# Edge softmax of a graph network: the maximum per destination inside each tile instead of after all tiles

**Profiler page.** How to read it: one execution, slowest core, us unless ns; L and a number is a source line. 1 busy time by engine, 2 the same in 40 slices (tenths; PEclk the granted TensorE clock), 3 DMA queues, 4 the chain that set the end, 5 groups by cost and what they waited for, 6 DMA issues and landing times.

```text
span 3021.0 us, 33003 instructions
## 1 busy us (share of the span) xinstructions
PE 2003.0 (66%) x6500; PEld 798.4 (26%) x6501; DVE 2399.9 (79%) x4773; ACT 757.9 (25%) x1167; POOL 1191.9 (39%) x1017
## 2 busy tenths in 40 slices
PE   0001678887887888776678820466629888787797
PEld 0000233333333333332233300222202222222243
DVE  3543899999899999985669969888889988887800
ACT  2211233333333333332223300233300111111212
POOL 4847677777777777765545500000000000000000
PEclk9999999999999999997889965799969999898988
DMA  3334333333333333322211110466610000000000
GB/s 127 135 115 151 55 64 62 64 72 62 63 63 67 61 62 72 63 52 48 46 49 53 58 68 0 135 183 182 185 26 4 1 1 0 0 0 0 0 1 3
DMA packets 198156, 185.25 MB, mean 61 GB/s; under 512 B 142594, under 2 KB 155729, under 8 KB 196938
## 3 DMA queue, kind: packets, MB, share of 16 engines
q1 hardware_dynamic: 156454, 110.06, 14.0%
q0 software_dynamic: 36816, 41.66, 7.7%
q10 hardware_dynamic: 4832, 33.00, 2.7%
HBM read 107.19 MB, written 78.14 MB: 61 GB/s over the span
## 4 chain that ended last, share of the span: by engine, by line
PE 25%; POOL 22%; issue 19%; DMA 16%; DVE 14%; DVEq 2%; ACT 1%; SPq 1%; ACTq 0%; POOLq 0%
POOL h_stage L528 19%; PE quad L785 13%; DMA md<-group_sums 4%; PE quad L823 3%; DMA edge_rows<-h_stage 2%; POOL blk_f L574 2%; PE bank L686 2%; DVE mt L1308 2%; PE bank L753 2%; DMA blk_f<-edge_rows,est_i 2%; DMA h_stage<-in_x,src_ring 2%; DVE em L1236 2%; PE quad L781 1%; DMA wf<-in_L_gnn_b_msg 1%; PE quad L786 1%
## 5 line engine op out<-in xcount | busy, mean ns | idle before, releaser
L528 POOL DMA_INDIRECT h_stage<-in_x,src_ring x784 | 902.8, 1152 | 239.0 <-issue 234.1
L686 PE MATMUL bank<-em,identf 128*128 128x512 f32 x1776 | 917.5, 620 | 89.7 <-ACT spb L929 89.0
L1236 DVE TENSOR_TENSOR em<-quad,blk_f 128x1024 f32<-128x1024 f32 x444 | 526.6, 1217 | 144.6 <-PE quad L676 93.8
L785 PE MATMUL quad<-hot_key,hot_lo 128*128 128x500 bf16 x1260 | 460.5, 401 | 31.3 <-DVE hot_key L1406 1.3
L1406 DVE TENSOR_SCALAR hot_key<-iota_key,key_s 128x500 bf16<-128x500 f16 x1260 | 437.0, 347 | 0.0
L686 PEld LDWEIGHTS bank<-em,identf 128*128 128x128 f32 x1776 | 322.1, 196 | 352.5 <-issue 252.8
L1405 DVE TENSOR_SCALAR hot_lo<-iota_lo,lo_s 128x128 bf16<-128x128 f16 x1260 | 315.6, 250 | 75.9 <-PE quad L785 75.3
L676 PE MATMUL quad<-wst,eft 100*128 100x512 bf16 x888 | 271.8, 411 | 36.3 <-DVE em L1236 36.0
L918 ACT ACTIVATE em<-em 128x1024 f32<-128x1024 f32 x222 | 231.3, 1055 | 158.8 <-DVE em L1281 152.1
L1244 DVE TENSOR_TENSOR em<-em 128x1024 f32<-128x1024 f32 x222 | 270.3, 1218 | 0.0
L1281 DVE TENSOR_TENSOR em<-em,spb 128x1024 f32<-128x1024 f32 x222 | 261.2, 1218 | 0.0
(11 more groups left out here) (265 smaller groups left out, 1801.1 us busy)
## 6 DMA issues: line engine op xcount, KB each, us to landing
md<-group_sums SPq DMA_DIRECT2D x136, 384.0 KB, 3.1
group_sums<-spb SPq DMA_DIRECT2D x111, 384.0 KB
edge_rows<-rows_f ACTq DMA_DIRECT2D x8, 3222.7 KB
h_stage<-in_x,src_ring POOLq DMA_INDIRECT x784
ef_in<-in_edge_attr ACTq DMA_DIRECT2D x8, 781.2 KB
edge_rows<-h_stage SPq DMA_DIRECT2D x97, 64.0 KB, 4.3
fence<-fence_d SPq DMA_DIRECT2D x1, 3840.2 KB, 11.6
blk_f<-edge_rows,est_i POOLq DMA_INDIRECT x97, 3.6
```

The costliest lines, as they stand in the source:

```text
L528: pool.indirect_dma_start(h_stage[:, k, j, :], None, x, bass.IndirectOffsetOnAxis(ap=src_ring[:, c % 2, n % HCH, j:j + 1], axis=0)).then_i ...
L686: mm = pe.matmul(bank[5][:, :], identf[:, :], em[:, b, j, :, :, :].rearrange("p i a o -> p (i a o)"), start=(j == 0), stop=(j == G - 1))
L785: pe.matmul(bank[b % 4][:, 0:CW], hot_lo[:, q, :], hot_key[:, q, :], start=False, stop=False).then_inc(hot_used, 1)
L1236: dve.tensor_tensor(em[:, b, 2 * q:2 * q + 2, :, :, :].rearrange("p j i a o -> p j i (a o)"), quad[:, 2 * q % 4:2 * q % 4 + 2, :].rearrang ...
```

**Old kernel.**

- time, median of 3 runs: 3014.87 us (3011.19 to 3017.92)
- profiled execution: its time, and its span: 3022.87 us, 3021.0 us
- busy in the span: TensorE matmul, VectorE, ScalarE, GpSimd: 66%, 79%, 25%, 39%
- edge loop: first fetch issued, last sums stored (the chain): 313.85 us, 1759.74 us
- 800 to 1200 us (edge loop), 400 us: matmul, VectorE, GpSimd busy: 332.13, 377.19, 307.49 us
- 1780 to 1860 us (scans), 80 us: matmul, VectorE busy: 0.00, 79.89 us
- 1860 to 2250 us (join), 390 us: matmul, VectorE busy: 195.98, 351.69 us

**Task.**

```python
w_m = (efeat @ W_msg + b_msg).reshape(E, in_f, -1)
w_a = (efeat @ W_attn + b_attn).reshape(E, in_f, -1)
h_src = feat[src][:, :, None]
e1, e2 = w_m * h_src, w_a * h_src
seg_max = jax.ops.segment_max(e2, dst, num_segments=N)
ex = jnp.exp(e2 - seg_max[dst])
denom = jax.ops.segment_sum(ex, dst, num_segments=N)
attn = ex / denom[dst]
ft = jax.ops.segment_sum(e1 * attn, dst, num_segments=N)
return ft.sum(axis=1)
```

**Modification.** Every tile finds the maximum of each run of equal destinations inside itself: TensorE turns the group maxima, VectorE scans them forward and backward with a fence at each new run, and TensorE subtracts the run's maximum from the scores in PSUM (scores times identity, plus the turned maximum times minus identity). ScalarE takes the exponential from PSUM. The matmul that summed the slots with the identity now sums with a one-hot of run numbers, so rows are sums per destination. GpSimd scatters them to the node table in DRAM, which is zeroed before; the first and last run of a tile, which neighbours may share, go to a small table and are joined once after the loop. The passes over all maxima and the join of 136 steps are gone; the node sums are loaded in five parts.

```diff
 # GpSimd
+            def scatter(t, b, index):
+                pool.wait_ge(sums_kept, t + 1)
+                pool.nop(nofuse=True)
+                pool.indirect_dma_start(node_sums, bass.IndirectOffsetOnAxis(ap=index, axis=0), spb[:, b, :], None,
+                                        bounds_check=NP - 1, oob_is_err=False).then_inc(spill_out[b], 16)
...
+            pool.wait_ge(zeros_set, 48)
             for t in range(HSTEPS):
                 fetch_early(t + 1)
                 for n in range(blocks_by(t), blocks_by(t + 1)):
                     collect(n)
+                if t >= 4:
+                    scatter(t - 4, (t - 4) % 3, run_row[:, t - 4:t - 3])
 # TensorE
-                mm = pe.matmul(bank[5][:, :], identf[:, :], em[:, b, j, :, :, :].rearrange("p i a o -> p (i a o)"),
+                if j == 0:
+                    pe.wait_ge(run_hot_ready, t + 1)
+                mm = pe.matmul(bank[5][:, :], run_hot[:, b, :], em[:, b, j, :, :, :].rearrange("p i a o -> p (i a o)"),
...
+            def subtract(t, b, q):
+                if q == 0:
+                    pe.wait_ge(run_scanned, 4 * t + 4)
+                if q >= 2:
+                    pe.wait_ge(exp_done, PAIRS * t + q - 1)
+                else:
+                    ge(pe, exp_done, PAIRS * t + q - 1)
+                to = bank[7 - q % 2]
+                pe.matmul(to[:, :].rearrange("p (k o) -> p k o", o=F), identf[:, :], scores(b, 2 * q, 2), start=True, stop=False)
+                for h in range(2):
+                    mm = pe.matmul(to[:, :].rearrange("p (j h c) -> p j h c", j=2, h=2)[:, :, h, :], run_max[:, b, h, :],
+                                   minus_f[:, :].unsqueeze(1).to_broadcast([P, 2, P]), start=False, stop=(h == 1))
+                mm.then_inc(runs_subtracted, 1)
...
-                totals(0, 1, 2)
-                if before >= 1:
-                    turn_max(t - 1, (b + 2) % 3)
-                totals(3)
+                subtracts(0, 1)
                 for j in (4, 5):
                     message(t, b, j)
-                totals(4)
+                totals(4, 5)
                 for j in (6, 7):
                     message(t, b, j)
-                totals(5)
+                subtracts(2)
+                totals(6, 7)
+                subtracts(3)
                 if left >= 2:
                     turn(t + 2, (b + 2) % 3)
-                totals(6)
-                for j in range(4):
-                    if left >= 1:
+                if left >= 1:
+                    for j in (0, 1):
                         message(t + 1, (b + 1) % 3, j)
-                totals(7)
+                turn_max(t, b)
+                if left >= 1:
+                    for j in (2, 3):
+                        message(t + 1, (b + 1) % 3, j)
+                if before >= 1:
+                    for j in range(G // 2):
+                        total(t - 1, (b + 2) % 3, j)
 # ScalarE
+            def exps(t, b, *pairs):
+                for q in pairs:
+                    act.wait_ge(runs_subtracted, PAIRS * t + q + 1)
+                    act.activation(scores(b, 2 * q, 2), bank[7 - q % 2][:, :].rearrange("p (k o) -> p k o", o=F), ACT.Exp).then_inc(exp_done, 1)
 # VectorE
-                for q in range(2):
-                    slots = em[:, b, 4 * q:4 * q + 4, :, 0, :]
-                    dve.tensor_tensor(slots, slots, spb[:, b, 0:C].rearrange("p (i o) -> p i o", i=F).unsqueeze(1)
-                                      .to_broadcast([P, 4, F, F]), ALU.subtract).then_inc(shifted, 1)
+                if isinstance(t, int) and t == 0:
+                    dve.wait_ge(fence_in, 16)
+                dve.wait_ge(max_turned, t + 1)
+                for h in range(2):
+                    dve.nop(nofuse=True)
+                    dve.tensor_tensor_scan(run_max[:, b, h, :], fence[:, 0, bass.ds(t * P, P)], bank[6][:, h * P:(h + 1) * P], 0.0,
+                                           ALU.add, ALU.max).then_inc(run_scanned, 1)
+                for h in range(2):
+                    dve.wait_ge(run_scanned, 4 * t + h + 1)
+                    dve.nop(nofuse=True)
+                    back = run_max[:, b, h, ::-1]
+                    dve.tensor_tensor_scan(back, fence[:, 1, bass.ds(t * P, P)], back, 0.0, ALU.add, ALU.max).then_inc(run_scanned, 1)
 # after the loop (VectorE; TensorE and ScalarE scale the ends, GpSimd scatters them)
+            for k in range(5):
+                dve.wait_ge(node_in[k], 16)
+                pairs = acc[:, 5 * k:5 * k + 5, :].rearrange("p t (i a o) -> p t i a o", i=F, a=2)
...
```

More of the change, by code:

```diff
@@ L41 @@
 SROWS = -(-E // SR)
-STEPS = -(-(T + NT) // 4) * 4
+ENDS = 2 * T
 WIN = 20
@@ L114, in program @@
         counts = sb("counts", [1, 3], I32)
-        step_tile = sb("step_tile", [1, STEPS], I32)
-        step_win = sb("step_win", [1, STEPS], I32)
-        step_own = sb("step_own", [P, STEPS], F32)
+        minus_f = sb("minus_f", [P, P], F32)
+        ends_no = sb("ends_no", [P, ENDS], F32)
+        ends_fence = sb("ends_fence", [P, ENDS + 1], F32)
+        ends_run = sb("ends_run", [P, ENDS], F32)
+        ends_row = sb("ends_row", [1, ENDS], I32)
+        ends_node = sb("ends_node", [T, 2], I32)
+        ends_at = sb("ends_at", [T, 2], F32)
+        x_sb = sb("x_sb", [P, NT, F], F32)
+        x1 = sb("x1", [P, NT, F], F32)
+        st1 = sb("st1", [P, NT], F32)
+        st2 = sb("st2", [P, NT], F32)
         win_iter = sb("win_iter", [1, NW + 1], I32)
@@ L161, in program @@
         carry_b = sb("carry_b", [T, 4], F32, tables)
[L162 to L165, removed]
+        new_run = sb("new_run", [T, P], F32, tables)
+        run_at = sb("run_at", [T, P], F32, tables)
+        run_last = sb("run_last", [T, P], F32, tables)
+        run_node = sb("run_node", [T, P], F32, tables)
+        past_last = sb("past_last", [T, 1], F32, tables)
+        ends_new = sb("ends_new", [P, ENDS], F32, tables)
+        ends_own = sb("ends_own", [P, ENDS], F32, tables)
+        ends_pair = sb("ends_pair", [T, 2], F32, tables)
+        fence_r = sb("fence_r", [T, 2, P], BF16, tables)
         gm = sb("gm", [P, 4, T], F32, tables)
@@ L192, in program @@
         levels = ExitStack()
-        mt = sb("mt", [P, 2, S], F32, levels)
+        fence = sb("fence", [P, 2, S], BF16, levels)
+        est_i = sb("est_i", [P, T + 1], I32, levels)
+        gate = sb("gate", [P, (T + 1) * G], BF16, levels)
+        run_col = sb("run_col", [P, T], F32, levels)
+        run_row = sb("run_row", [P, T], I32, levels)
+        ends_max = sb("ends_max", [P, 2, T, 2], F32, levels)
         level1 = ExitStack()
@@ L199, in program @@
         mx = sb("mx", [P, 2, F, F], F32, level1)
-        spb = sb("spb", [P, 3, 3 * C], F32, level1)
+        gmax = sb("gmax", [P, 3, C], F32, level1)
+        run_max = sb("run_max", [P, 3, 2, P], F32, level1)
+        run_hot = sb("run_hot", [P, 3, P], F32, level1)
+        spb = sb("spb", [P, 3, 2 * C], F32, level1)
         estc = sb("estc", [P, 3], I32, level1)
-        est_i = sb("est_i", [P, T + 1], I32, level1)
-        gate = sb("gate", [P, (T + 1) * G], BF16, level1)
+        nodec = sb("nodec", [P, 3], I32, level1)
         level1.close()
-        scans = ExitStack()
-        fence = sb("fence", [P, S + 1], BF16, scans)
-        scans.close()
         level2 = ExitStack()
[L210 to L216, removed]
+        ends_top = sb("ends_top", [P, 2, T, 2], F32, level2)
+        ends_sums = sb("ends_sums", [T, 2, 2 * C], F32, level2)
+        ends_hot = sb("ends_hot", [T, 2, ENDS], F32, level2)
+        ends_out = sb("ends_out", [T, 2, 2 * C], F32, level2)
+        acc = sb("acc", [P, NT, 2 * C], F32, level2)
+        sum0 = sb("sum0", [P, NT, F], F32, level2)
+        square0 = sb("square0", [P, NT, F], F32, level2)
         level2.close()
         levels.close()
[L220 to L224, removed]
         ginx = ExitStack()
@@ L289, in program @@
+        node_in = [sem(f"node_in{i}") for i in range(5)]
+        ends_spilled = [sem(f"ends_spilled{i}") for i in range(3)]
         ef_ld = [sem(f"ef_ld{i}") for i in range(2)]
@@ new lines, in _ @@
+            sp.dma_start(fence_d.rearrange("a (t p) -> t a p", p=P), fence_r[:, :, :]).then_inc(fence_out, 16)
+            sp.wait_ge(ends_ready, 1)
+            sp.dma_start(ends_owner_d.rearrange("(t a) -> t a", a=2), ends_pair[:, :]).then_inc(ends_out_d, 16)
+            sp.wait_ge(fence_out, 16)
+            sp.dma_start(fence[:, :, :].rearrange("p a s -> p (a s)"),
+                         fence_d.rearrange("(b a) s -> b (a s)", b=1).to_broadcast([P, 2 * S])).then_inc(fence_in, 16)
+            sp.wait_ge(ends_out_d, 16)
@@ L408, in spill @@
+            sp.wait_ge(ends_rows_out, 32)
+            sp.dma_start(ends_at[:, :], ends_run_d.rearrange("(t a) -> t a", a=2)).then_inc(ends_rows_in, 16)
+            with nc.allow_non_contiguous_dma(reason="the node of each row of the joined ends"):
```

(198 more changed lines are left out.)

241 lines of the change are left out of this document (111 added, 130 removed).

**Outcome.** Slower: a run takes 0.83% more time than it did.

The kernel takes 3037.86 us after the change (median of 4 runs, 3036.44 to 3042.55), against 3013.03 us before: a ratio of 1.0083, 95% interval 1.0065 to 1.01. It became slower, by 25 us. The profiled execution took 3038.93 us, with a span of 3037.1 us.

The account below looks back on a forecast made before the run. TensorE was taken to become the limit at 16.3 us a step, 16.9 with stalls. The sum was 3015 + 430 - 403 + 25 = 3067 us; predicted 3065 us, range 2970 to 3185.

Parts of the forecast that it names:

- TensorE becomes the limit of the loop: Edge loop: four subtractions of 1.72 us each add 6.9 us a step, lifting TensorE to 16.3 us.
- No engine is full in the loop before: Edge loop before the change: a step takes 13.2 us, with TensorE's own share about 9.4 us.
- A few stalls, so 16.9 us a step and 430 us more for the loop: Edge loop: stalls lift TensorE's 16.3 us to 16.9; 111 steps grow about 430 us against the 13.0 us average.
- the way to a faster kernel: Edge loop: no stalls at 16.3 us, zeroing hidden behind fetches, growth only 365 us, end about 2975 us; faster 0.25.
- Scatters on GpSimd, which had no price in the forecast: Edge loop: no time given for GpSimd's scatters; only two scatters behind the loop counted, within about 40 us.
- Behind the loop 403 us less: After the loop: 443 us go; joining 240 ends, two scatters and five loads of node sums cost about 40 us.
- Ahead of the loop 25 us more, for zeroing and the fence: Before the loop: fence round trips shorten, but zeroing and loading twice the fence delay the start, 25 us net.

**Why the direction was right and the size was twice too large.**

The main cause of the outcome: subtracting the maximum on TensorE costs three quarters of what the removed passes give back. With the subtraction taken out of the changed kernel, and all else of the change left in, it took 2715.45 us instead of 3037.86, and the loop 1508 us instead of 1832. The passes behind the loop gave back 420 us. Of the 97 us that the subtraction's 323 leave, the other 63 us by which the loop grew, a start that comes 41 us later and a division that ends 9 us later take more than all: 113 us.

- *TensorE becomes the limit of the loop: right.* It was busy 332 us of 400 before and 400 of 400 after, and with the products of the maximum alone left out, which stream for 3.44 us, the step fell by 3.46 us. A subtraction was put at 1.72 us and measured 1.72; the stream of one step was put at 16.3 us and measured 16.25.
- *No engine is full in the loop before: not so, though the sum did not rest on it.* VectorE was busy 377 us of 400. GpSimd was busy 307 and stood for 81 more in gaps of 0.30 us in which it waited for nothing that the profile shows. The average of 13.0 us a step, from which the growth was reckoned, held twelve slow steps of 17 to 29 us; the others took 12.1 us.
- *A few stalls, so 16.9 us a step and 430 us more for the loop: the term that failed.* There are hardly any stalls in the loop. It grew by 386 us: 111 steps of 16.25 us are 1804 us, and mainly the first step, which fills the pipeline, brings it to 1832. The allowance rested on no row. In each step TensorE sums four slots of the tile before while VectorE runs the four scans (0.36 to 0.40 us each, where 0.3 had been put), and the exponentials come in time: in the whole run the passes of the scores against the identity waited 4.2 us. That is 44 us of error, more than the whole net change. A step of 16.3 us had been named as the way to a faster kernel; that step came true, and the kernel was slower all the same, since the loop's first steps and the late start ate what it left.
- *Scatters on GpSimd, which had no price in the forecast: right only while TensorE is full.* Without the subtraction the loop was still 63 us longer than the 1446 us before the change; with the scatters gone too, it took 1407 us. A scatter adds 1.4 us a step to GpSimd, which is the next limit: without the subtraction its busy time and its gaps fill 390 us of 400. Leaving out only the products of the maximum takes 382 us of streaming from TensorE and took 287 from the loop.
- *Behind the loop 403 us less: close.* 445 us became 25 us, not 40, but the division in five parts ends 9 us later, which leaves 411 us.
- *Ahead of the loop 25 us more, for zeroing and the fence: too little, and the cause was half wrong.* The first fetch came 41 us later. Moving the zeroing to the beginning changed nothing (3039.9 us). The time lay in a round trip of 240 numbers through DRAM: written in 32.2 us behind 240 short rows of the fence in the same queue, loaded back in 27.3 us behind the fence's own load. With that load put behind the ends, and the zeroing at the beginning, the kernel took 3021.78 us, at a ratio of 1.0025 (1.0012 to 1.0038) instead of 1.0083. Beside the run with the zeroing alone, on the same chip, that is 18 us, most of the loss of 25. With the ends also written ahead of the fence's rows, the ratio was 0.9987 (0.9974 to 1.0), on another chip, whose own kernel before took 3026.59 us.

The terms add up: 386 + 41 - 411 = +16 us between the two profiled executions, where 430 + 25 - 403 = +52 had been forecast.

What stays open: what part of the 63 us that remain without the subtraction is the scatters' alone. Leaving them out took 101 us from the loop, but TensorE's mean clock between 800 and 1200 us was then 0.95 instead of 0.89, and that run was on the other chip.

**What to carry to other kernels.**

Work moved onto an engine with idle time is free only up to its idle time. Before, TensorE needed 9.4 us of a step of 13; the change asked 6.9 more, and each microsecond past the step was paid 111 times. When the streaming rate can be read off the rows of the same instruction, use it as it stands, and price a stall only if a row shows the wait. A few short rows on the chain should be issued ahead of all that can wait in their queue; here the load of the fence, moved behind them, gave back 18 us.

**What the runs showed that I had not expected.**

- A store waits for the rows queued before it. Writing the 120 short rows of the ends took 31.1 us behind 240 rows of the fence and 14.0 us when it went first, with the same large write of edge rows beside both. The Trainium skill ("DMA: Bandwidth & Descriptors", section "Queues, rings and completion order") says that each DMA engine consumes the descriptors of a ring in order, and that SyncE's transfers share one ring on each of them. The trace agrees: between these two kernels only the order of these transfers was changed, and the write lost 17 us, though they ran on two chips.
- The same busy time came at different clocks. From 800 to 1200 us TensorE was busy 332.13 us at a mean granted clock of 0.98 before the change, and 330.30 us at 0.89 without the subtraction; with no gap at all it stayed at 1.00, which is 2.4 GHz. Means below 1.00 hold some time at 1.2 GHz. The Trainium skill ("TensorE: Matmul & The Clock Gate", section "What's actually happening") says that the throttled state is the default and that activity lifts it. The loop without gaps agrees with it, and the two others show that the busy share alone does not give the clock.
